# A state-space layer and three convolutions on one chip: the last read-out of the scan rearranged, a shorter second normalisation, and the third convolution's windows moved to ScalarE

## The chip, the cores and the metric

One Trainium2 chip, all eight cores. The batch holds four images of 128 channels by 128 x 128 pixels. Cores 2i and 2i+1 both take image i: each computes layers 0 to 2 for the whole image, and layer 3 for its own half of the rows (16 of 32 tiles). No data passes between cores. The metric is the device time of the slowest core in microseconds (us); the kernel before takes 2392.49 us (median of three runs, 2391.96 to 2392.53).

## The reference, cut to what matters

Each layer adds its result to its input: `x = x + layer(gn(x))`, where gn normalises over groups of four channels and the whole image.

```
layer 0: tokens = pixels; layer norm over channels; Mamba block:
   xz = xn @ W_in; causal conv of 4 taps, silu -> u; dt, B, C = u @ W_xproj; delta = softplus(dt @ W_dt + b)
   h = exp(delta*A) * h + delta*u*B    (16 states per inner channel, 256 inner channels, 16384 steps)
   y = sum over states of h * C, + u * D;  out = (y * silu(z)) @ W_out
layer 1: a grouped 3x3 conv makes, per pixel and group, a 3x3 kernel; that kernel is applied to the pixels, then a 1x1 conv
layer 2: 3x3 conv, bias, times a squeeze-excitation gate taken from the mean
layer 3: 3x3 conv + bias + a product of 16x16 low Fourier modes of image and weights
```

## The kernel before, in words

The image stays in SBUF (`xres`). Work goes in 32 tiles of 4 image rows (512 pixels). Every engine runs a program of its own, in an order written out by hand, and engines wait for each other through semaphores (`wait_ge`). In what follows L numbers are lines of the kernel before. "PE" is TensorE, "DVE" VectorE, "ACT" ScalarE, "POOL" GpSimd, "SP" SyncE, which only issues DMAs.

**Layer 0, the scan.** A tile has 8 units (2 channel halves x 4 groups of states), so there are 256 units, each of four scans of 128x512 on DVE (`scan`, L1258). One step w of `steps()` stands for one unit; `AT` (L62) gives each stage's offset. A finished scan is multiplied by C. For units 1, 3 and 5 of a tile POOL does this, with C spread by DMA; for the others DVE does (`read_out`, L1276), with C spread by a matmul on PE into bank 3, `c_ps` (`bcast_c`, L471). That bank is single: `bcast_c(q)` waits until DVE's product before it is done. Then PE sums four states each into `y_ps` (`sums`, L486, eight instructions on 32 columns), DVE multiplies y with silu(z) (`gate`, L1322), and PE projects (`project`, L525 to L532): the identity times the tile of x, then two halves of W_out, accumulated in `mid_ps[1]`. ACT copies that back into `xres` with a running sum (`keep_sum`, L874) and later takes sums of squares (`keep_squares`, L879). PE's, DVE's and ACT's orders at the end of the scan are: PE: C for the last unit (255), sums of 253 and 254, sums of 255, project(31). DVE: scans of 255, product of 254, gate 0, product of 255, gate 1.

**The norm between layers 0 and 1** (`group_norm`, L455 on PE, L752 on ACT, L1214 on DVE, `moments` L1196). DVE: sum the tiles' sums, five small steps to mean and variance of a channel; PE: average over the group (a matmul with one column); DVE: three steps; PE again for the variance; ACT: Ln and Exp; DVE: the shift, `gshift`. Then ACT writes the first window of layer 1: a row of zeros (L916) and the image rows (L917). PE forms the kernels by columns (`by_columns`, L574, three float32 matmuls, two instructions each); ACT reads them (`high_columns`, L902).

**Layers 2 and 3, fast convolution.** Per tile: a window of 6 padded rows, normalised; POOL turns it into four parts (`transform`, L1116: three instructions, L1122 with 768 columns, L1123 and L1124 with 384 each, from SBUF to SBUF); ACT rounds them (`high_products`, L969, 128x1536); DVE takes the rest (`low_products`, L1408, L1410); PE multiplies (`conv`, L646, 36 matmuls); ACT copies one product (`copy_m2`, L976); DVE combines (`outputs`, L1414, L1420 and L1424). In layer 3, PE also has `low_rows` (8 small matmuls) and a matmul of two instructions with the table `tab_b`, which waits until ACT has copied `low[p]` (L1043). DVE then writes the window three tiles ahead (L1514, `window` L1243, a 128x768 `tensor_scalar` L1241) and adds tile and image into the output buffer (`store_tile`, L1502, L1506, both inputs in SBUF); SP stores it. In layer 2 ACT writes the windows, two tiles ahead.

The order of tile t in layer 3, before:

```
PE    conv(t) | low_rows(t+1) | table(t)                  POOL  phases(t+1) | transform(t+2)
ACT   low copy(t) | copy_m2(t) | high_products(t+2)
DVE   low_products(t+1) | outputs(t) | window(t+3) | store_tile(t)
```

## Time and profile before

| | us |
|---|---|
| median of three runs | 2392.49 |
| the profiled execution, its own time | 2403.47 |
| its span, first to last instruction (core 6, the slowest) | 2401.7 |
| spans of cores 0 to 3 | 2386.5 to 2388.5 |
| spans of cores 4 to 7 | 2398.5 to 2401.7 |
| DVE busy | 2240.4 (93%) |
| POOL busy | 2041.6 (85%) |
| PE busy | 1828.8 (76%) |
| ACT busy | 1405.6 (59%) |
| scan stage on core 6 | about 80 to 1757 |
| from the scan's end into layer 1 | 1757 to 1787 |
| layer 1, layer 2 | 1787 to 2066, 2066 to 2301 |
| tiles of layer 3 | 2301 to 2402 |

The profile shows one execution. Times in its rows are microseconds from the first instruction; the second number of a row is how long the group took. The mean granted clock of PE is 0.884 to 0.887 of full speed on cores 0 to 3 and 0.868 to 0.873 on cores 4 to 7. Busy shares are averages over stages with different limits, so each edit below has to be read in its own stage.

### The profile page before, as it was taken

Reading aid. Unit: us, or ns where it says so; the run is one execution under the profiler, and the core shown is the slowest. Engines: PE = TensorE matmul, PEld = TensorE weight load, DVE = VectorE, ACT = ScalarE, POOL = GpSimd, SP = SyncE. Lnnn points to the kernel's source line nnn. Section 1 sums busy time; section 2 is a strip of 40 time slices with the busy share of each in tenths; the row PEclk is TensorE's granted clock in tenths of the full one; section 3 lists DMA queues with packets and bytes.
Section 4 is the critical chain, followed back from the end, with each engine's and each line's share of the span. In section 5 each row is a group of like instructions: output and inputs, shape, how many; then the busy total and the mean of one; then the engine's idle time right before and its main releaser. Section 6 shows DMA issues by size and latency. Waiting matters only on the chain.

```text
span 2401.7 us, 23916 instructions; the slowest of 8 cores (2386.5 to 2401.7 us)
## 1 busy us (share of the span) xinstructions
PE 1828.8 (76%) x6982; PEld 826.2 (34%) x6982; DVE 2240.4 (93%) x2231; ACT 1405.6 (59%) x2324; POOL 2041.6 (85%) x658
## 2 busy tenths in 40 slices
PE   4677887767777767777776776777569899799888
PEld 2222222222222222222222222222125555598777
DVE  4699999999999999999999999999969999799878
ACT  1666667776767777676777766676532222365422
POOL 1599998999999999999999999999949899666466
PEclk9677779888888888888888888898689999899899
DMA  5767766666777766777766777776610000000001
GB/s 165 121 113 105 105 118 112 99 101 113 120 107 121 115 97 102 124 111 108 125 106 98 108 125 108 112 124 99 105 42 0 1 0 1 1 14 13 12 27 45
DMA packets 121570, 205.31 MB, mean 85 GB/s; under 512 B 21728, under 2 KB 27104, under 8 KB 120544
## 3 DMA queue, kind: packets, MB, share of 16 engines
q1 hardware_dynamic: 120960, 203.18, 51.4%
q10 hardware_dynamic: 480, 0.60, 0.2%
q8 instruction: 56, 0.92, 0.1%
q14 instruction: 74, 0.61, 0.1%
HBM read 12.86 MB, written 4.19 MB: 7 GB/s over the span
## 4 chain that ended last, share of the span: by engine, by line
POOL 23%; PE 19%; DVE 18%; issue 15%; ACT 11%; SPq 9%; DMA 6%; ACTq 0%; POOLq 0%; DVEq 0%
PE bank L444 18%; POOL arena L1087 13%; SPq L371 8%; DVE arena L1272 5%; POOL over L1106 5%; DMA arena<-arena 5%; DVE v_part L1410 3%; ACT bank L778 3%; DVE arena L1280 3%; POOL over L1109 3%; POOL over L1112 1%; ACT L857 1%; ACT bank L860 1%; DVE arena L1420 1%; ACT arena L872 1%
## 5 line engine op out<-in xcount | busy, mean ns | idle before, releaser
L1272 DVE TENSOR_TENSOR_SCAN arena<-bank,state,arena 128x512 f32<-128x512 f32 x1024 | 1225.6, 1262 | 4.0 <-ACT bank L778 2.4
L1087 POOL TENSOR_TENSOR arena<-arena 128x2048 f32<-128x2048 f32 x254 | 1145.1, 4539 | 4.9 <-DMA arena<-arena 4.1
L778 ACT ACTIVATE bank<-arena,small 128x512 f32<-128x512 f32 x1024 | 699.4, 688 | 420.6 <-DVE arena L1272 416.2
L444 PE MATMUL bank<-arena,w_early 128*128 128x512 f32 x960 | 559.7, 709 | 60.7 <-ACT arena L835 33.6
L1097 POOL TENSOR_TENSOR arena<-arena 128x2048 f32<-128x2048 f32 x96 | 433.9, 4520 | 95.8 <-ACT state L764 94.1
L444 PE MATMUL bank<-arena,w_c 128*128 128x512 f32 x704 | 405.6, 713 | 121.6 <-DVE arena L1288 119.7
L444 PE MATMUL bank<-arena,small 128*32 128x512 f32 x2048 | 299.9, 682 | 205.9 <-DVE arena L1280 202.1
L1280 DVE TENSOR_TENSOR arena<-arena,bank 128x2048 f32<-128x2048 f32 x160 | 362.6, 2267 | 26.8 <-PE bank L444 26.8
L444 PEld LDWEIGHTS bank<-arena,w_early 128*128 128x128 f32 x960 | 200.6, 224 | 423.2 <-issue 385.0
L444 PEld LDWEIGHTS bank<-arena,w_c 128*128 128x128 f32 x704 | 157.6, 229 | 322.8 <-issue 168.9
L444 PE MATMUL bank<-v_part,w_hl 128*128 128x256 f32 x1728 | 224.0, 289 | 20.2 <-DVE v_part L1410 20.2
L444 PEld LDWEIGHTS bank<-v_part,w_hl 128*128 128x128 f32 x1728 | 214.0, 195 | 36.8 <-DVE v_part L1410 29.2
L1381 DVE TENSOR_TENSOR over<-bank,arena 128x512 f32<-128x512 f32 x288 | 185.5, 683 | 11.9 <-PE bank L444 10.7
L444 PEld LDWEIGHTS bank<-arena,small 128*32 128x32 f32 x2048 | 48.2, 114 | 417.7 <-DVE arena L1280 278.0
L1106 POOL TENSOR_TENSOR over<-over 128x1024 f32<-128x1024 f32 x62 | 147.1, 2395 | 41.4 <-DVE over L1381 41.4
L444 PE MATMUL bank<-hl,w_hl 128*128 128x512 f32 x288 | 149.2, 572 | 1.3 <-DVE over L1381 0.9
L444 PE MATMUL bank<-xres,square 128*128 128x512 f32 x64 | 53.1, 925 | 81.2 <-DVE arena L1301 80.4
L917 ACT ACTIVATE arena<-xres,small 128x768 f32<-128x768 f32 (+1 forms) x64 | 65.6, 1026 | 55.3 <-DVE over L1381 55.3
L1122 POOL TENSOR_TENSOR v_win<-arena 128x768 f32<-128x768 f32 x24 | 38.3, 1596 | 69.9 <-DVE v_part L1410 30.7
L980 ACT ACTIVATE arena<-bank 128x256 f32<-128x256 f32 x48 | 18.5, 385 | 123.9 <-PE bank L444 123.9
L444 PE MATMUL bank<-arena,square 128*128 128x512 f32 x128 | 76.2, 679 | 10.5 <-ACT arena L817 9.2
L444 PE MATMUL bank<-over,w_c 128*128 128x512 f32 x142 | 72.6, 609 | 4.9 <-DVE xres L1354 1.4
(144 smaller groups left out, 1893.2 us busy)
## 6 DMA issues: line engine op xcount, KB each, us to landing
arena<-arena SPq DMA_DIRECT2D x512, 256.0 KB, 4.7
arena<-arena SPq DMA_DIRECT2D x764, 64.0 KB, 4.0
xres<-in_x SPq DMA_DIRECT2D x7, 1024.0 KB, 16.0
out<-arena SPq DMA_DIRECT2D x16, 256.0 KB, 2.0
arena<-over SPq DMA_DIRECT2D x32, 64.0 KB
arena<-in_w SPq DMA_DIRECT2D x2, 576.0 KB, 5.8
xres<-in_x SPq DMA_DIRECT2D x2, 512.0 KB, 25.0
arena<-in_conv_rows SPq DMA_DIRECT2D x1, 512.0 KB, 25.5
```

Source lines behind the costliest of these rows:

```text
L371: sp.dma_start(dst[h][:, d, :], part).then_inc(signal[h], 16)
L444: return pe.matmul(dst, lhs, rhs, start=start, stop=stop)
L778: act.activation(da_ps[i % DA_BANKS][:, :], delta_rep[h][:, d, :], ACT.Exp, scale=a_neg[:, QUADS * k + d:QUADS * k + d + 1]).then_inc(S["d ...
L917: return act.activation(dst[:, first:last, 1:W + 1], px(t, WIN_ROWS, 1).rearrange("p (r w) -> p r w", w=W)[:, first:last, :], ACT.Identity ...
L1087: pool.tensor_tensor(chain[q % X_BUFS], du_rep[h], b_sb[g].unsqueeze(1).broadcast_to([C, QUADS, T]), ALU.mult).then_inc(S["drive_ready"], 1)
L1097: pool.tensor_tensor(x, x, c_sb[g].unsqueeze(1).broadcast_to([C, QUADS, T]), ALU.mult).then_inc(S["pprod_ready"], 1)
L1106: pool.tensor_tensor(pr[:, lo:lo + 2, :], pr[:, lo:lo + 2, :], pr[:, lo + 2:lo + 4, :], ALU.add).then_inc(S["addp_done"], 1)
L1109: pool.tensor_tensor(pr[:, 0:2, :], pr[:, 0:2, :], pr[:, 4:6, :], ALU.add).then_inc(S["addp_done"], 1)
L1272: dve.tensor_tensor_scan(x, da_ps[i % DA_BANKS][:, :], x, state[:, QUADS * k + d:QUADS * k + d + 1], ALU.mult, ALU.add).then_inc(S["scan_r ...
L1280: dve.tensor_tensor(x, x, c_ps[:, :].unsqueeze(1).broadcast_to([C, QUADS, T]), ALU.mult).then_inc(S["prod_ready"], 1)
L1381: dve.tensor_tensor(prods[p][:, k, :].rearrange("p (r w) -> p r w", r=ROWS), bank[4 + (TAPS * t + k) % BC_BANKS][:, :].rearrange("p (r w) ...
L1410: dve.tensor_tensor(v_hl[p][1], v_win[p], v_hl[p][0].bitcast(F32), ALU.subtract).then_inc(S[f"v_low{layer}"], 1)
```

## The change

Four things. (1) C for the last unit goes into `mid_ps[0]`, a bank that is free by then, right after C for unit 254; DVE's product of that unit is cut into four, and the sums of each quarter wait for that quarter alone; the identity and the first half of the last projection are issued ahead of the sums of the last unit. (2) The norm of layer 1 averages the two totals over the group at once, in one matmul of two columns; DVE then has two steps to the (negative, unscaled) variance, and ACT takes Ln of it from SBUF with a scale. (3) PE runs three matmuls whose result isn't used before that norm's matmul, and two behind it (`keep_clock`); the row of zeros of the first window is written before the norm. (4) From window 3 on, ACT writes layer 3's windows, behind `high_products`.

```diff
@@ moments, DVE
-                dve.tensor_reduce(totals, ...).then_inc(done, 1)
-                dve.tensor_scalar(mv, totals, 1.0 / (H * W), None, ALU.mult)
-                dve.tensor_tensor(dmean, mv[:, 0:1], neg_mean, ALU.add)
-                dve.tensor_scalar(neg_dmean, dmean, -1.0, None, ALU.mult)
-                dve.scalar_tensor_tensor(out=mv[:, 1:2], in0=dmean, scalar=neg_dmean, in1=mv[:, 1:2], ...)
+                dve.tensor_reduce(totals, ...).then_inc(S["mv_ready"], 1)
+                dve.wait_ge(S["gmean_ps"], 2)
+                dve.wait_ge(S["neg_ready"], 2)
+                dve.tensor_scalar(dmean, work0[:, 0:1], (H * W) ** -0.5, shift_scaled, ALU.mult, ALU.add)
+                dve.wait_ge(S["gmean_ready"], 3)
+                dve.scalar_tensor_tensor(out=gvar, in0=dmean, scalar=dmean, in1=work0[:, 1:2], op0=ALU.mult,
+                                         op1=ALU.subtract).then_inc(S["gvar_ready"], 1)
+                dve.tensor_scalar(gmean, work0[:, 0:1], 1.0 / (H * W), None, ALU.mult)
+                scale_shift(2)
@@ group_norm(0), DVE
+            dve.tensor_scalar(shift_scaled, gmean, -float((H * W) ** 0.5), None, ALU.mult)
@@ group_norm, PE
+                if layer == 1:
+                    mm(work0[:, 0:2], groupmat, totals).then_inc(S["gmean_ps"], 1)
+                    return
@@ group_norm, ACT
+                if layer == 1:
+                    act.wait_ge(S["gvar_ready"], s)
+                    act.activation(glog, gvar, ACT.Ln, bias=eps_gn, scale=-1.0 / (H * W))
@@ bcast_c, PE
-                if vectored(q):
+                if q == NUNITS - 1:
+                    pe.wait_ge(S["du0_ready"], TILES)
+                elif vectored(q):
                     pe.wait_ge(S["prod_ready"], vectored(q))
-                mm(c_ps[:, :], c_sel[:, k % GROUPS, :], dts[t % 2])
+                mm((mid_ps[0] if q == NUNITS - 1 else c_ps)[:, :], c_sel[:, k % GROUPS, :], dts[t % 2])
@@ sums, PE
+                    if q == NUNITS - 1:
+                        pe.wait_ge(S["last_prod"], d + 1)
@@ PE's steps
-                if q and not on_pool(q):
+                if q and not on_pool(q) and q < NUNITS - 1:
                     bcast_c(q)
+                if q == NUNITS - 2:
+                    bcast_c(q + 1)
...
+                if w == NUNITS:
+                    project(TILES - 1, 0)
...
-                    (identity and both halves of W_out, behind gate_done of both)
+                    if t < TILES - 1:
+                        project(t, 0)
+                    project(t, 1)
@@ behind the steps, PE
+            keep_clock(3)
             pe.wait_ge(S["kernels_in"], KERNELS_IN)
             group_norm(1)
+            keep_clock(2)
@@ ACT
+            act.activation(win[0][:, 0, 1:W + 1], ident, ACT.Copy, scale=0.0)
             group_norm(1)
@@ read_out, DVE
+                if q == NUNITS - 1:
+                    for d in range(QUADS):
+                        dve.tensor_tensor(x[:, d, :], x[:, d, :], mid_ps[0][:, :], ALU.mult).then_inc(S["last_prod"], 1)
+                    return
@@ layer 3, ACT
+            def window3(t, p):
+                act.wait_ge(S["own_rows"], OWN + 1)
+                act.wait_ge(S["v_ready3"], 3 * (t - 1))
+                act.activation(win[p][:, :, 1:W + 1], px(t, WIN_ROWS, 1)..., ACT.Identity,
+                               scale=grstd, bias=gshift).then_inc(S["win3"], 1)
                 if left == 2:
                     high_products(t + 2, p, 3)
+                if t + 3 < OWN:
+                    window3(t + 3, 1 - p)
@@ layer 3, DVE
-                if t + 3 < OWN:
-                    dve.wait_ge(S["v_ready3"], 3 * (t + 2))
-                    window(t + 3, 1 - p, "win3")
```

## Rows read from the trace of the kernel before

**Rows 1.** Timeline, scan's end: start, us, engine, line, out<-in, count, idle before

```profile
1759.65 2.04 PE L444 MATMUL bank<-arena,w_early 128*128 128x512 f32 x2 [8.04 <-DVE arena L1280]
1761.63 4.35 PE L444 MATMUL bank<-arena,small 128*32 128x512 f32 x24
...
1766.06 0.69 DVE L1322 TENSOR_TENSOR arena<-bank,arena 128x512 f32<-128x512 f32 x1 [2.04 <-PE bank L444]
...
1766.80 1.12 PE L444 MATMUL bank<-xres,square 128*128 128x512 f32 x2 [0.82 <-DVE arena L1322]
...
1767.77 1.88 PE L444 MATMUL bank<-arena,w_early 128*128 128x512 f32 x4
...
1769.68 0.60 ACT L876 ACTIVATE xres<-bank 128x512 f32<-128x512 f32 x1 [11.41 <-PE bank L444]
```

**Rows 2.** Timeline, the norm ahead of layer 1 and its first matmuls

```profile
1771.26 0.21 DVE L1198 TENSOR_REDUCE small<-tile_sums 128x2 f32<-128x64 f32 x1 [4.51 <-issue]
...
1772.46 0.56 PE L444 MATMUL bank<-small,square 128*128 128x1 f32 x2 [2.81 <-DVE small L1206]
1773.12 0.16 DVE L1227 COPY small<-bank 128x1 f32<-128x1 f32 x1 [0.81 <-PE bank L444]
...
1774.41 0.26 ACT L755 ACTIVATE small<-bank,small 128x1 f32<-128x1 f32 x1 [3.20 <-PE bank L444]
...
1775.13 0.31 ACT L916 ACTIVATE arena<-square 128x128 f32<-128x128 f32 x1 [0.23 <-DVE small L1237]
...
1775.35 1.82 ACT L917 ACTIVATE arena<-xres,small 128x640 f32<-128x640 f32 x2
...
1776.31 5.49 PE L444 MATMUL bank<-arena,w_c 128*128 128x512 f32 x6 [1.93 <-ACT arena L917]
...
1781.83 0.60 ACT L904 ACTIVATE v_part<-bank 128x512 fp32r<-128x512 f32 x1 [4.66 <-PE bank L444]
```

**Rows 3.** PE in stretches: us, busy (instructions), granted clock, DMA share, GB/s

```profile
1768.00:1770.00 2.00, 1.64 (x4) 1.00 0.00 0
...
1776.00:1781.90 5.90, 5.49 (x6) 0.50 0.82 235
```

**Rows 4.** Timeline, layer 3, where DVE and POOL meet

```profile
2344.51 0.68 DVE L1506 TENSOR_TENSOR arena<-arena,xres 128x512 f32<-128x512 f32 x1
2344.68 1.86 POOL L1122 TENSOR_TENSOR w_early<-arena 128x768 f32<-128x768 f32 x1 [1.41 <-DVE arena L1241]
2345.12 3.04 DVE L1410 TENSOR_TENSOR v_part<-v_win,v_part 128x1536 fp32r<-128x1536 f32 x1
...
2346.50 2.34 POOL L1123 TENSOR_TENSOR w_early<-arena 128x384 f32<-128x384 f32 x1
```

**Rows 5.** Timeline, the same kinds of work where they don't meet

```profile
2154.44 1.04 ACT L917 ACTIVATE arena<-xres,small 128x768 f32<-128x768 f32 x1
...
2297.50 1.49 POOL L1122 TENSOR_TENSOR v_win<-arena 128x768 f32<-128x768 f32 x1
...
2299.74 0.83 POOL L1124 TENSOR_TENSOR v_win<-arena 128x384 f32<-128x384 f32 x1
...
2388.13 1.76 DVE L1410 TENSOR_TENSOR v_part<-w_early,v_part 128x1536 fp32r<-128x1536 f32 x1 [0.72 <-ACT v_part L973]
```

**Rows 6.** Timeline, layer 3: roundings of tiles 3, 5, 15, and convolutions 2, 15

```profile
2308.89 6.96 PE L444 MATMUL bank<-v_part,w_hl 128*128 128x256 f32 x36 [3.17 <-DVE v_part L1410]
...
2310.35 1.48 ACT L973 ACTIVATE v_part<-w_early 128x1536 fp32r<-128x1536 f32 x1 [4.21 <-POOL w_early L1124]
...
2325.05 1.49 ACT L973 ACTIVATE v_part<-w_early 128x1536 fp32r<-128x1536 f32 x1 [1.65 <-POOL w_early L1124]
...
2386.61 1.49 ACT L973 ACTIVATE v_part<-w_early 128x1536 fp32r<-128x1536 f32 x1 [1.63 <-POOL w_early L1124]
...
2390.58 4.87 PE L444 MATMUL bank<-v_part,w_hl 128*128 128x256 f32 x36
...
2396.34 0.39 ACT L980 ACTIVATE arena<-bank 128x256 f32<-128x256 f32 x1 [4.61 <-PE bank L444]
```

More of the change, by code:

```diff
@@ L495, in sums, with project @@
                 m.then_inc(S["sums_done"], 1)
+            def project(t, h):
+                pe.wait_ge(S["gate_done"], HALVES * t + h + 1)
+                if h == 0:
+                    pe.wait_ge(S["du1_ready"], min(t + 3, TILES))
+                    mm(mid_ps[1][:, :], ident, px(t), stop=False)
+                m = mm(mid_ps[1][:, :], w_out[:, h, :], zs[t % ZS_BUFS][:, h, :], start=False, stop=(h == 1))
+                if h == 1:
+                    m.then_inc(S["proj_ready"], 1)
             def convolved(t, h):
@@ L526, in _ @@
                 if t is not None:
-                    pe.wait_ge(S["gate_done"], HALVES * (t + 1))
-                    pe.wait_ge(S["du1_ready"], min(t + 3, TILES))
-                    mm(mid_ps[1][:, :], ident, px(t), stop=False)
-                    for h in range(HALVES):
-                        m = mm(mid_ps[1][:, :], w_out[:, h, :], zs[t % ZS_BUFS][:, h, :], start=False, stop=(h == 1))
-                    m.then_inc(S["proj_ready"], 1)
+                    if t < TILES - 1:
+                        project(t, 0)
+                    project(t, 1)
                 t = tile_at(w, "norm_in")
@@ L753, in group_norm @@
                 s = layer + 1
-                act.wait_ge(S["gvar_ps"], s)
-                act.activation(glog, gvar_ps, ACT.Ln, bias=eps_gn).then_inc(S["glog_ready"], 1)
+                if layer == 1:
+                    act.wait_ge(S["gvar_ready"], s)
+                    act.activation(glog, gvar, ACT.Ln, bias=eps_gn, scale=-1.0 / (H * W)).then_inc(S["glog_ready"], 1)
+                else:
+                    act.wait_ge(S["gvar_ps"], s if layer == 0 else s - 1)
+                    act.activation(glog, gvar_ps, ACT.Ln, bias=eps_gn).then_inc(S["glog_ready"], 1)
                 act.wait_ge(S["glog_ready"], s)
@@ L880, in keep_squares @@
                 act.wait_ge(S["x0_upd"], t + 1)
-                act.wait_ge(S["neg_ready"], 1)
+                act.wait_ge(S["neg_ready"], 2)
                 act.wait_ge(S["xn_ready"], min(t + 4, TILES))
@@ L909, in high_kernels, with fill_window @@
                 act.activation(hl[p][:, :], bank[3][:, :], ACT.Identity, bias=b_kg).then_inc(S["kh_ready"], 1)
-            def fill_window(dst, t):
+            def fill_window(dst, t, skip_first=False):
                 first, last = int(t == 0), WIN_ROWS - int(t == TILES - 1)
                 for r in range(WIN_ROWS):
-                    if not first <= r < last:
+                    if not first <= r < last and not (skip_first and r == 0):
                         act.activation(dst[:, r, 1:W + 1], ident, ACT.Copy, scale=0.0)
@@ L1033, in _ @@
             high_products(1, 1, 3)
+            def window3(t, p):
+                act.wait_ge(S["own_rows"], OWN + 1)
+                act.wait_ge(S["v_ready3"], 3 * (t - 1))
+                act.activation(win[p][:, :, 1:W + 1], px(t, WIN_ROWS, 1).rearrange("p (r w) -> p r w", w=W),
+                               ACT.Identity, scale=grstd, bias=gshift).then_inc(S["win3"], 1)
             act.wait_ge(S["o_ps"], 1)
@@ L1196, in moments, with scale_shift @@
             def moments():
[L1197 to L1207 removed]
+                dve.tensor_reduce(totals, tile_sums[:, :, :], mybir.AxisListType.X, ALU.add).then_inc(S["mv_ready"], 1)
+                dve.wait_ge(S["gmean_ps"], 2)
+                dve.wait_ge(S["neg_ready"], 2)
+                dve.tensor_scalar(dmean, work0[:, 0:1], (H * W) ** -0.5, shift_scaled, ALU.mult,
+                                  ALU.add).then_inc(S["gmean_ready"], 1)
+                dve.wait_ge(S["gmean_ready"], 3)
+                dve.scalar_tensor_tensor(out=gvar, in0=dmean, scalar=dmean, in1=work0[:, 1:2], op0=ALU.mult,
+                                         op1=ALU.subtract).then_inc(S["gvar_ready"], 1)
+                dve.tensor_scalar(gmean, work0[:, 0:1], 1.0 / (H * W), None, ALU.mult).then_inc(S["gmean_ready"], 1)
+                scale_shift(2)
+            def scale_shift(s):
+                dve.wait_ge(S["gmean_ready"], 2 * s)
+                dve.wait_ge(S["grstd_ready"], s)
+                dve.scalar_tensor_tensor(out=gshift, in0=gmean, scalar=-1.0, in1=grstd, op0=ALU.mult,
+                                         op1=ALU.mult).then_inc(S["gshift_ready"], 1)
             def split_part(of, c):
@@ L1218, in group_norm @@
                 if layer == 1:
-                    moments()
-                else:
-                    dve.bn_aggr(mv, stats[:, :, :].rearrange("p t s -> p (t s)")).then_inc(S["mv_ready"], 1)
+                    return moments()
+                dve.bn_aggr(mv, stats[:, :, :].rearrange("p t s -> p (t s)")).then_inc(S["mv_ready"], 1)
                 if layer == 3:
@@ L1235, in group_norm @@
                     split_part(1, 2)
-                dve.wait_ge(S["grstd_ready"], s)
-                dve.scalar_tensor_tensor(out=gshift, in0=gmean, scalar=-1.0, in1=grstd, op0=ALU.mult,
-                                         op1=ALU.mult).then_inc(S["gshift_ready"], 1)
+                scale_shift(s)
             def normalise(dst, src):
```

21 lines of the change are left out of this document (6 added, 15 removed).

## The prediction

> **What bounds the kernel now.** I read the page first: DVE is busy 93% of the span, POOL 85%, PE 76%. That is an average, so I went on to the timeline of the places that the change touches. There are two, and in neither is DVE simply full.
>
> The first is the passage from the last scan into layer 1, 1757 to 1787. In [rows 1] look at what stands before each start: PE has sat idle for 8.04 us, until DVE's product of unit 254 frees C's bank. Then it does C, 24 sums, and, behind the last gate, the projection. From there the chain of waits is a single file: ACT, DVE, PE, DVE, PE, ACT, DVE, ACT, PE, ACT [rows 1, 2]. Whatever is taken from it comes off the time, as layer 1 starts with its first kernels and all 32 tiles then follow on DVE. The granted clock [rows 3] is 1.00 while PE projects, and 0.50 when it forms the first columns.
>
> The second is layer 3. Roundings (`high_products`) of tiles 5 and 15 start 61.56 us apart [rows 6]: 6.156 us a tile. DVE and POOL get in each other's way there [rows 4]: DVE's rest (L1410) takes 3.04 us and not 1.76, POOL's L1123 2.34 and not the 0.83 of its twin L1124 [rows 4, 5].
>
> **The last unit.** Between DVE's product of 254 and the last gate, PE loses C's pair (1761.63 - 1759.65 = 1.98 us) and the sums of 253 (a third of 4.35, 1.45), which move into the idle 8.04. It gains the identity and half of W_out, two pairs. At the half clock a pair is the same 1.98, so 3.96; at the full clock four instructions take 1.88 [rows 1]. Net -1.5 to +0.5. I take 0, since the pairs come in this stretch early, where the first pair of before was slow. DVE's four quarters, each like the gate's 0.69, make 2.76 against the one product's 2.3, but they start some 1.6 us sooner, as nothing waits for PE, and PE only comes to them around 1764.2. That cover gone, they would cost 0.5. Behind the gate, identity and W_out ran from 1766.80 to 1767.77 + 1.88 = 1769.65, 2.85 us. One pair is left: 1.12. **-1.7 us** (bounds -3.2 and -1.2).
>
> **The norm.** From the reduction (1771.26) to ACT's row of zeros (1775.13) is 3.87 us [rows 2]. After: reduction and hand-over 0.4; matmul to DVE 0.66 (1772.46 to 1773.12); mean 0.2; variance and hand-over 0.25; from Ln over Exp and the shift to ACT's window 0.72 (1774.41 to 1775.13). Sum 2.23, **-1.64**. The row of zeros goes ahead of it, into time in which ACT waits: 0.31, of which the next instruction hid 0.09, **-0.22**. DVE's added step for the scaled shift, at the start of the program, is one of 0.16 and beside PE's matmuls: 0 to 0.16, I take 0.
>
> PE has to be free, though. A projection's pair and three filler matmuls are eight instructions, at the full clock 0.43 each (1.88 for four, 0.17 of it the last one's end) [rows 1]. From 1766.80 they hold PE until 1770.25. ACT gets the projection at 1767.95, and the reduction starts 1.58 later (1769.68 to 1771.26), at 1769.53, so its matmul could go at 1769.93. The fillers make it **+0.32** late. At 0.86 each they would end at 1773.7, +3.8.
>
> **The clock.** If PE keeps its full clock, the six instructions of the first columns take 6 x 0.43 + 0.17 = 2.75 us, not 5.49 [rows 2]: **-2.74**. Before, the clock was 1.00 at 1768 to 1770 [rows 3] and PE then did nothing until 1772.46. Now it works from 1766.8 to 1770.7 without a stop, and the second group of fillers (four instructions, 1.72) carries it to 1772.4. ACT's window would start at 1770.25 + 1.83 = 1772.08, and the columns 0.96 later (1776.31 less 1775.35), at 1773.04, so the second fillers have 0.6 us of room. Bounds 0 and -2.74. All of this part: -1.7 - 1.64 - 0.22 + 0.32 - 2.74 = **-6.0 us**. What was late is now late by 6 us less everywhere; the loads that SP issues behind the last tile of x move with it, and their first reader is six tiles into layer 1.
>
> **Layer 3's windows.** DVE loses an instruction per tile, ACT gains one of 1.04 [rows 5]. It now stands in a ring: round tile k, write window k+1, POOL transforms k+1, round k+1. Before, DVE wrote the window a tile earlier, off that ring.
>
> How long a turn is depends on how POOL and DVE share. In [rows 4] L1122 and L1410 overlap. L1122 ends at 2346.54, L1410 at 2348.16, 1.62 later, about what it takes alone; L1123, issued at 2346.50, ends at 2348.84, 0.68 after that. I read it as strict turns: an instruction of the one waits until the other's is through. Then a turn of the ring is: rounding 1.52 with the hand-over; DVE's rest takes its turn at once, 1.62; the window (1.04) lies beside it; POOL 3.07 (2297.50 to 2299.74 + 0.83) [rows 5]; 0.03. Sum **6.24 us**, against 6.156 before, where I had hoped for PE's own 5.7 (from 2390.58 to 2396.34 [rows 6]). If nothing collided it would be 1.40 + 1.04 + 0.06 + 3.07 + 0.03 = 5.6, and PE's 5.7 would rule.
>
> The Trainium skill, "SBUF — State Buffer", section "SBUF: two separate sides", says that DVE with two SBUF inputs and GpSimd hold their shared pair as an exclusive lock for a whole instruction, and the other blocks. By that the turn is the 6.24 above and the window moved to ScalarE can't bring a tile under it; shared bandwidth would give the last rival below. The trace agrees (1.62 and 0.68).
>
> The start and the end of the layer gain. DVE's rest of tile 2 starts some 0.6 sooner (an estimate for the window instruction in front of it, from the 0.68 of the store beside it) and meets no transform, which saves 1.3 of its 3, so convolution 2 starts at about 2307.0 and not 2308.89. That one took 6.96 us in the half clock, and tile 4's rounding stood behind it in ACT's order; it no longer does. Rounding of 3 stays at 2310.4 (POOL waits for DVE's rest and its store), 4 comes at 2316.65, 5 at 2322.9, against 2325.05: -2.2. Ten turns at +0.08: +0.8, so tile 15 is rounded at 2385.3. Before, 9.73 us passed from there to the last copy, as convolution 14 was in the way; now rest and hand-overs 3.3, then 5.76: 9.06. **-2.0 us** in all. A low copy and a table matmul of tile 1 come 1 us later behind the first window; convolution 2 waits longer for its rest than for them.
>
> Sum: -6.0 - 2.0 = -8.0. The profiled execution takes 2403.47 (span 2401.7 and 1.8 around it), so 2395.5. It is 10.98 above the median of the runs; I take the same 8 off that: **2384.5 us**.
>
> **Rivals.**
> A, the store slips in. DVE's store (0.68, both inputs in SBUF) also takes turns with POOL. POOL's last instruction asks 1.52 + 1.62 + 2.24 = 5.4 us after a rounding starts. The store stands behind rounding, window, low copy, table pair, copy and outputs, 5.5 to 6 us by my estimate from rows of their kinds. Should the store come first, a turn is 0.6 longer: 12 x 0.6 = 7.2, time 2391.7. For it: so little lies between them. Against: both hang on the same rounding, so they move together.
> B, the fillers do not hold the clock, or it is already low when they start. Then they are 3.5 us in the way, and the columns gain nothing: -6.0 + 3.5 + 2.7 = 0.2, with layer 3 2390.6. For: PE rests 0.8 us for the gate just before. Against: 1.00 at 1768 to 1770, though before PE had done much more just then. Half of it, fillers fast but the clock lost later: 2387.2.
> C, slower. In layer 3 the two share, and every overlap costs POOL what it costs in [rows 4]: 1.86 + 2.34 + 0.83 = 5.03. The ring is then 1.49 + 1.04 + 5.03 + 0.1 = 7.66, 12 turns at +1.5 make 18, time 2392.5 - 6.0 + 18 - 0.7 = 2403.8. It decides from a turn of 6.85 on, where all gains are spent. For: the durations taken at face value. Against: the ends in [rows 4], each one instruction after the other.
>
> **How the numbers follow.** Forecast 0.70, A 0.11, B 0.11 (its half with it), C 0.08. Forecast's own range 2381 to 2388, from the bounds of the last unit (-1.5, +0.5), turns of 6.1 to 6.4 (-1.7, +1.9) and a clock that comes or goes elsewhere by a pair or two. The range given, 2380.5 to 2391, takes in B and leaves most of A and all of C out. A measurement can tell 0.2%, 4.8 us: under 2387.7 is faster. The forecast lies there but for 0.02, half of B with it: 0.72. A, the rest of B and of the forecast are within it: 0.19. C and a little of A: 0.09.
>
> **What would show it.** Right: the first projection's pair ahead of the last sums, one pair behind the gate and 1.9 us from gate to ACT's copy; reduction to window 2.6 us; the six column instructions in some 2.7 us at clock 1.00; roundings in layer 3 every 6.2 us with L1410 at 1.76. Wrong: a clock of 0.50 at the columns (B), a store between L1123 and L1124 and turns of 6.8 (A), L1410 at 3 us beside long transforms (C), or turns of 5.7, which would put the time near 2380.

## The result, and the profile after

The changed kernel takes 2385.26 us (median of 8 runs, 2384.42 to 2387.46) against 2392.39 for the kernel before on the same chip: ratio 0.9971, 95% interval 0.996 to 0.9982. That is 7.1 us or 0.3% less, past the 0.2% that the prediction took for the bound (the interval ends just short of it, at 0.18%), and 0.8 us above the forecast of 2384.5. In some executions of any of these kernels the cores of one die show a lower granted clock and take longer; the ratios, and the times of the experiments, leave those out.

The profiled execution of after lasted 2384.42 us; the first line of its page gives the spans of the cores.

```profile
span 2382.6 us, 23949 instructions; the slowest of 8 cores (2377.3 to 2382.6 us)
```

Both traces are cut here into the same stages on all eight cores, each between the starts of two instructions. The profiled execution of before was 11 us above its median because its cores 6 and 7 spent 1675 to 1678 us in the scan stage and the others 1666, and cores 4 and 5 were longer in layers 2 and 3; so the table takes what most cores show (the first row is the mean of eight).

| stage, us | before | after | change |
|---|---|---|---|
| DVE's product of unit 254 to the last gate | 8.2 (7.96 to 8.82) | 8.16 (7.76 to 8.56) | 0 |
| last gate to reduction | 5.20 | 3.48 | -1.72 |
| reduction to ScalarE's first window | 3.68 (4.09 on core 6) | 2.46 | -1.22 |
| window to ScalarE's reading of the first columns | 6.33 to 6.48 | 3.85 | -2.55 |
| columns to the first product of layer 1 | 5.25 | 5.25 | 0 |
| layer 1 | 282.65 | 282.0 to 283.5 | -0.6 to -0.3 on six cores, +0.8 to +0.9 on two |
| layer 2, to ScalarE's copy of the shared product | 226.3 | 225.9 to 228.0 | -0.4 on five cores, +1.0 to +1.7 on three |
| that copy to the last copy of layer 3 | 99.9 | 97.7 | -2.2 |

The four changes sum to -7.7 us. Layers 1 and 2, which the change doesn't touch, differ by 1.5 to 2 us from core to core in after, and the slowest core sets the time. In the profiled execution of before, six cores agree within 0.3 us in either layer; but the first experiment below, which has the same program up to layer 3, shows three of eight cores 1.3 to 1.8 us longer in layer 1, so the kernel before has this spread too. Where it stands is looked at in the part on the wander and in the last two experiments.

The timeline of after on core 2 (start us, us, engine, line, operation, in brackets the idle time before it) at the scan's end answers to [rows 1, 2]:

```profile
1747.15 1.94 PE L445 MATMUL bank<-arena,small 128*32 128x512 f32 x8 [1.02 <-DVE arena L1321]
...
1749.02 1.69 PE L445 MATMUL bank<-xres,square 128*128 128x512 f32 x2
1750.54 1.02 PE L445 MATMUL bank<-arena,w_early 128*128 128x512 f32 x2
1751.49 1.07 PE L445 MATMUL bank<-arena,small 128*32 128x512 f32 x8
1752.63 0.69 DVE L1363 TENSOR_TENSOR arena<-bank,arena 128x512 f32<-128x512 f32 x1 [2.54 <-PE bank L445]
1753.37 1.12 PE L445 MATMUL bank<-arena,w_early 128*128 128x512 f32 x2 [0.81 <-DVE arena L1363]
1754.34 2.74 PE L445 MATMUL bank<-square 128*128 128x512 f32 x6
1754.54 0.60 ACT L901 ACTIVATE xres<-bank 128x512 f32<-128x512 f32 x1 [8.67 <-PE bank L445]
...
1755.97 0.30 ACT L924 ACTIVATE arena<-square 128x128 f32<-128x128 f32 x1
1756.11 0.21 DVE L1231 TENSOR_REDUCE small<-tile_sums 128x2 f32<-128x64 f32 x1 [2.79 <-issue]
...
1756.91 0.28 PE L445 MATMUL bank<-small,square 128*128 128x2 f32 x2
...
1758.57 1.84 ACT L943 ACTIVATE arena<-xres,small 128x640 f32<-128x640 f32 x2 [0.31 <-DVE small L1245]
...
1759.54 2.84 PE L445 MATMUL bank<-arena,w_c 128*128 128x512 f32 x6 [0.53 <-ACT arena L943]
1762.42 0.60 ACT L930 ACTIVATE v_part<-bank 128x512 fp32r<-128x512 f32 x1 [2.02 <-PE bank L445]
```

Ahead of the gate (L1363) PE does the sums of 254, the two pairs of the projection and the sums of 255. Behind it one pair of 1.12 is left on PE (two instructions where [rows 1] had six), and ScalarE copies 1.91 us after the gate's start. The fillers (bank<-square) stand where PE rested, the row of zeros (L924) is out of the chain, one matmul of two columns takes the place of two hand-overs, and the first columns take 2.84 and not 5.49 [rows 2]. PE is idle for 0.53 us ahead of them, where it was for 1.93. In stretches (us, busy, granted clock, DMA share, GB/s), the answer to [rows 3]:

```profile
1755.00:1757.00 2.00, 2.00 (x7) 1.00 0.00 0
1757.00:1759.00 2.00, 2.00 (x7) 1.00 0.70 194
1759.00:1761.00 2.00, 1.47 (x5) 1.00 1.01 353
1761.00:1763.00 2.00, 1.39 (x4) 1.00 0.94 285
```

The granted clock is at its upper level throughout, and the columns of before had the lower one.

One turn of layer 3 on the same core, in the middle of the layer, answers to [rows 4]:

```profile
2336.16 1.49 ACT L999 ACTIVATE v_part<-v_win 128x1536 fp32r<-128x1536 f32 x1 [2.06 <-POOL v_win L1158]
2337.55 1.01 ACT L1064 ACTIVATE arena<-xres,small 128x768 f32<-128x768 f32 x1
2337.68 1.76 DVE L1451 TENSOR_TENSOR v_part<-v_win,v_part 128x1536 fp32r<-128x1536 f32 x1 [1.01 <-ACT v_part L999]
...
2338.64 2.14 POOL L1156 TENSOR_TENSOR w_early<-arena 128x768 f32<-128x768 f32 x1 [1.87 <-ACT arena L1064]
...
2340.74 0.83 POOL L1157 TENSOR_TENSOR w_early<-arena 128x384 f32<-128x384 f32 x1
...
2341.54 0.82 POOL L1158 TENSOR_TENSOR w_early<-arena 128x384 f32<-128x384 f32 x1
2342.05 0.85 DVE L1547 TENSOR_TENSOR arena<-arena,xres 128x512 f32<-128x512 f32 x1
2342.32 0.68 POOL L1183 TENSOR_TENSOR arena<-arena,ones 128x32 f32<-128x32 f32 x1
2342.39 1.49 ACT L999 ACTIVATE v_part<-w_early 128x1536 fp32r<-128x1536 f32 x1 [2.06 <-POOL w_early L1158]
```

The ring is closed: rounding, window, POOL's three transforms, rounding, 6.23 us later. All idle times name the member before. DVE's rest takes 1.76 and not 3.04; the one long transform (2.14 where 1.49 is its own time, [rows 5]) is the one that DVE's rest overlaps, and it ends 1.34 us behind it.

### The profile page after: what moved, and what is told of

It is laid out like the page before. It is cut to its first block, busy times and chain, and to the rows that moved or that the text cites. A ratio compares the mean times of both kernels' runs of the same rounds, so it can differ in the third digit from the quotient of the medians.

```text
span 2382.6 us, 23949 instructions; the slowest of 8 cores (2377.3 to 2382.6 us)
## 1 busy us (share of the span) xinstructions
PE 1800.5 (76%) x6990; PEld 820.7 (34%) x6990; DVE 2219.6 (93%) x2218; ACT 1416.8 (59%) x2337; POOL 2028.6 (85%) x658
## 4 chain that ended last, share of the span: by engine, by line
POOL 25%; issue 16%; PE 15%; DVE 15%; ACT 13%; SPq 9%; DMA 6%; ACTq 0%; POOLq 0%; DVEq 0%
PE bank L445 15%; POOL arena L1121 14%; SPq L372 9%; DVE arena L1309 5%; POOL over L1140 5%; DMA arena<-arena 5%; ACT bank L803 3%; DVE arena L1321 3%; POOL over L1143 3%; DVE v_part L1451 2%; ACT L882 1%; POOL over L1146 1%; ACT bank L885 1%; ACT arena L897 1%; ACT L808 1%
## 5 line engine op out<-in xcount | busy, mean ns | idle before, releaser
L445 PE MATMUL bank<-arena,w_early 128*128 128x512 f32 x960 | 544.3, 691 | 60.6 <-ACT arena L860 37.1
L445 PE MATMUL bank<-arena,w_c 128*128 128x512 f32 x704 | 394.2, 695 | 120.8 <-DVE arena L1329 120.3
L445 PE MATMUL bank<-arena,small 128*32 128x512 f32 x2048 | 294.2, 670 | 216.6 <-DVE arena L1321 207.5
L445 PE MATMUL bank<-v_part,w_hl 128*128 128x256 f32 x1728 | 226.4, 291 | 13.9 <-DVE v_part L1451 13.7
L1156 POOL TENSOR_TENSOR w_early<-arena 128x768 f32<-128x768 f32 x24 | 41.2, 1716 | 46.4 <-DVE v_part L1451 30.8
```

The lines of the kernel that those rows point to most:

```text
L445: return pe.matmul(dst, lhs, rhs, start=start, stop=stop)
L1156: pool.tensor_tensor(v_win[p][:, 0:2, :, :], first, third, ALU.subtract)
```

## The experiments

All kernels are the changed one with one edit, except the first, which is the kernel before with one part of the change. Times stand against the kernel before run on the same chip in between.

### Layer 3

**Only the window moved to ScalarE** (nothing of the passage):

```diff
 # kernel before, tile3 of ScalarE, behind high_products(t + 2, p, 3)
+                if t + 3 < OWN:
+                    window3(t + 3, 1 - p)
 # tile3 of DVE
-                if t + 3 < OWN:
-                    dve.wait_ge(S["v_ready3"], 3 * (t + 2))
-                    window(t + 3, 1 - p, "win3")
```

> The kernel before, with ScalarE writing layer 3's windows from the third on and nothing else changed. My theory (a ring of rounding, DVE's rest, POOL's transform in turns, 6.24 us a tile, with gains only at the layer's start and end): -2.2 us against the kernel before, as in the changed kernel, roundings 6.24 us apart, the passage into layer 1 unchanged. Rival 1, the gain in layer 3 needs the rest of the change (another phase of the clock as layer 3 starts): 0 to +1. Rival 2, the instruction taken off DVE is what counts (0.6 us times 13): -7 us.

Measured: 2390.13 us, ratio 0.9997 (0.9984 to 1.001). The copy of the shared product to the last copy took 97.7 us as in after, the passage what it took before (5.20, 3.68 to 3.81, 6.04 to 6.49). So the 2.2 us of layer 3 belong to this part alone, and it does nothing ahead of layer 3; in the whole time 2 us can't be told from none here.

**The window ahead of the low copy.** In the changed kernel window3 of tile t + 3 stands behind the rounding of t + 2. Put first in the loop body, it is written a turn sooner:

```diff
             def tile3(t, p, seen, left):
+                if t + 3 < OWN:
+                    window3(t + 3, 1 - p)
                 act.wait_ge(S["low_ps"], t + 1)
 ...
-                if t + 3 < OWN:
-                    window3(t + 3, 1 - p)
```

> The changed kernel, with ScalarE writing window t+3 first thing in tile t, ahead of the low copy, the copy and the rounding of tile t+2, so that the window no longer waits for a rounding. My theory: the ring is what sets 6.24 us; broken, PE's own work is next, 5.7 us a tile, and the layer ends about 13 x 0.5 = 6 us sooner than in the changed kernel (2379), with POOL's transform ready before it is needed. Rival, POOL and DVE are full between them, whatever the order (transform 3.07 + rest 1.62 + store 0.6 of turns, and waits between): 6.2 us a tile, no gain. Rival, the low copy and with it the table matmul come 1 us later behind the window: +0.5 a tile.

Measured: 2378.13 us, ratio 0.9939 (0.9926 to 0.9951); layer 3 took 91.95 us and not 97.7. Its turn, timeline of core 2:

```profile
2332.55 1.01 ACT L1064 ACTIVATE arena<-xres,small 128x768 f32<-128x768 f32 x1
...
2333.62 1.75 DVE L1451 TENSOR_TENSOR v_part<-w_early,v_part 128x1536 fp32r<-128x1536 f32 x1
...
2335.51 1.48 POOL L1156 TENSOR_TENSOR w_early<-arena 128x768 f32<-128x768 f32 x1 [2.44 <-DVE v_part L1451]
...
2336.60 0.39 ACT L1006 ACTIVATE arena<-bank 128x256 f32<-128x256 f32 x1 [2.87 <-PE bank L445]
2336.88 1.48 ACT L999 ACTIVATE v_part<-v_win 128x1536 fp32r<-128x1536 f32 x1
```

POOL now waits for DVE's rest (it reads the buffer that the transform writes) and not for the window, ScalarE for PE, and PE for nobody: a turn is 5.71 us, PE's own work. Nothing was taken away and no engine does less; the window only left the ring. That settles that the ring, and no engine's load, set the 6.23.

**The window written twice** (the second copy waits for the first, the transform for the second):

```diff
+                act.activation(win[p][...], px(t, ...), ACT.Identity, scale=grstd, bias=gshift).then_inc(S["twice"], 1)
+                act.wait_ge(S["twice"], t - 2)
                 act.activation(win[p][...], px(t, ...), ACT.Identity, scale=grstd, bias=gshift).then_inc(S["win3"], 1)
```

> The changed kernel, where ScalarE writes each of its layer 3 windows twice, the second behind a wait for the first. That is about 1.1 us more of ScalarE between a rounding and POOL's transform. My theory: the window lies beside DVE's rest in the turn (1.04 beside 1.62), so most of the addition is hidden: a turn is 1.40 + 2.05 + 0.06 + 3.07 + 0.03 = 6.6 us and not 6.24, in all +4 to +5 us against the changed kernel. Rival, POOL and DVE do not take turns and the 6.24 us have the window in them in full: turn 7.3 us, +13 us. Rival, another bound than the ring sets 6.24: no change.

Measured: roundings 6.64 us apart, layer 3 102.35 us and not 97.7, so 4.65 of the change's 7.7 us are spent. The whole is 2392.49, ratio 0.9998 (0.9979 to 1.0016), no difference to the kernel before; with 4 us to either side, the interval is too wide for the 3 us that the stages leave. Timeline of core 0:

```profile
2313.03 1.01 ACT L1064 ACTIVATE arena<-xres,small 128x768 f32<-128x768 f32 x1
2313.16 1.76 DVE L1454 TENSOR_TENSOR v_part<-v_win,v_part 128x1536 fp32r<-128x1536 f32 x1 [0.50 <-ACT v_part L999]
...
2314.08 1.03 ACT L1067 ACTIVATE arena<-xres,small 128x768 f32<-128x768 f32 x1
...
2315.18 1.48 POOL L1159 TENSOR_TENSOR w_early<-arena 128x768 f32<-128x768 f32 x1 [3.38 <-ACT arena L1067]
```

An added 1.05 us costs 0.41. The rest is what lay hidden: in after the window is through 0.88 us before DVE's rest (2338.56, 2339.44), and POOL's first transform gets on only as that rest ends. Now the rest (to 2314.92) is over before the second window (to 2315.11), the transform meets nothing and takes 1.48. A window of which each added microsecond lengthened the turn by one would have brought 7.3 us.

### The fillers

**No fillers** (`keep_clock(3)` and the second `keep_clock(2)` taken out):

> The changed kernel without the five filler matmuls around the norm of layer 1. My theory (the clock is what they hold): the six instructions of the first columns run at clock 0.50 and take 5.5 us, from window to their reading 6.4 and not 3.85 us, while the norm loses its wait for PE, from reduction to window 2.1 and not 2.46: +2.2 us against the changed kernel. Rival, the clock stays up without them, as PE now projects later and rests for a shorter time: -0.4 us.

Measured: 2388.91 us, ratio 0.9988 (0.9977 to 1.0). Reduction to window 2.09 and not 2.46, window to columns 6.26 to 6.50 and not 3.85. PE on core 0, stretches and timeline:

```profile
1758.00:1760.00 2.00, 0.79 (x1) 0.50 0.89 309
```

```profile
1756.51 0.35 PE L445 MATMUL bank<-small,square 128*128 128x2 f32 x2 [1.97 <-DVE small L1229]
1759.21 5.25 PE L445 MATMUL bank<-arena,w_c 128*128 128x512 f32 x6 [2.35 <-ACT arena L941]
```

Idle for 1.97 and then 2.35 us, PE is back at the lower clock and the six matmuls take 5.25. So the fillers are worth 2.5 us in the columns and cost 0.37 ahead of the window.

**Two fillers in the first group** instead of three:

> The changed kernel with two filler matmuls ahead of the norm's matmul, not three. My theory: the third only makes PE late (reduction to window 2.46 us); with two it is free in time, 2.1 us, and the clock still holds to the columns: -0.4 us. Rival, one filler less lets the clock fall on some cores: columns 6.3 us there and not 3.85, +2 us.

Measured: 2386.24 us, ratio 0.9965 (0.9953 to 0.9977); reduction to window 2.09 on all cores, columns 3.85 as before. The third filler is the whole of the 0.37: in the rows of after the group is through at about 1757, and the norm's matmul (1756.91) starts as it ends, 0.80 us behind the reduction's start and not 0.4.

**The first group only**:

```diff
             group_norm(1)
-            keep_clock(2)
```

> The changed kernel without the two filler matmuls behind the norm's matmul. PE then rests some 2.2 us before the first columns. My theory: the first three hold the clock at the start of the columns on most cores, but it falls on some during them, so window to reading is between 3.85 and 5 us, +0.5 us at most in the metric. Rival, the second two are what holds it: 5 to 6.4 us on every core, +2 us. Rival, none of the two matters: 3.85 everywhere, 0.

Measured: 2386.84 us, ratio 0.9968 (0.9953 to 0.9983), from three executions at 2386.6 to 2387.1 us. Window to columns is 3.85 on core 3 and 5.26 to 5.45 on the seven others. PE's timeline on core 0, then on core 3:

```profile
1759.32 4.32 PE L445 MATMUL bank<-arena,w_c 128*128 128x512 f32 x6 [2.35 <-ACT arena L942]
```

```profile
1761.38 2.84 PE L445 MATMUL bank<-arena,w_c 128*128 128x512 f32 x6 [2.35 <-ACT arena L942]
```

The same rest of 2.35 us, and the clock falls within the six matmuls (granted 0.84 from 1759.5 to 1761, then 0.50) on one core and stays at 1.00 on the other. Whether it falls isn't settled by the kernel's own timing alone; with the second group in place, in after and in every other run that has it, the stage is 3.85 us on all eight cores.

### The last unit

**The projection in one piece behind the last gate**, with the split product and C in the free bank kept:

```diff
-                if w == NUNITS:
-                    project(TILES - 1, 0)
 ...
-                    if t < TILES - 1:
-                        project(t, 0)
+                    project(t, 0)
                     project(t, 1)
```

> The changed kernel with the last projection in one piece behind both gates again; early C and the product in four stay. My theory, that PE's own work is the bound from DVE's product of unit 254 to the end of the projection: the two pairs leave the stretch ahead of the gate (gate 1.7 to 2 us sooner after that product, 6.2 to 6.6 us and not 8.2) and come back behind it (gate to reduction 5.2 and not 3.48), sum 0 within 0.5. Rival, the gate waits for DVE's quarters or the chain there has slack: gate unchanged, +1.7 us.

Measured: 2387.18 us, ratio 0.9976 (0.9958 to 0.9994). Timeline of core 2:

```profile
1751.60 1.12 PE L445 MATMUL bank<-xres,square 128*128 128x512 f32 x2
1751.71 0.69 DVE L1360 TENSOR_TENSOR arena<-bank,arena 128x512 f32<-128x512 f32 x1 [1.49 <-PE bank L445]
1752.56 1.88 PE L445 MATMUL bank<-arena,w_early 128*128 128x512 f32 x4
```

The gate came at 6.8 us (6.38 to 7.17) behind the product of 254 and not 8.16, and gate to reduction took 4.35 and not 3.48 (5.20 before): 1.4 gained, 0.87 lost, where the prediction's working (2.85 against 1.12 behind the gate) has 1.7 lost. This variant is thus some 0.5 us shorter than the change in this stage, too little for the whole time to show. The reason: in the changed kernel PE's work bounds this stretch, and the two matmul pairs in front of the last sums (identity and half of W_out) hold these up; and `project(31, 0)` waits for gate 0 alone, so its identity pair runs under gate 1 at no cost. The pairs take 2.45 to 3.26 us there and only 1.4 came back, as the last sums, which then follow at once, take 2.4 to 3.2 us to the gate and not 1.13: they wait for DVE's quarters and run in part at the granted clock of 0.50.

**The identity still earlier**, in the idle time ahead of unit 254's sums, the two halves of W_out behind their gates (and the window ahead of the low copy, as above):

```diff
                 if q == NUNITS - 2:
                     bcast_c(q + 1)
+                    pe.wait_ge(S["x0_upd"], TILES - 1)
+                    pe.wait_ge(S["du1_ready"], TILES)
+                    mm(mid_ps[1][:, :], ident, px(TILES - 1), stop=False)
 ... # project(31, 0), now without the identity, behind the last sums
```

> The kernel with the early window (the run before of that name), and the last projection in another order: the identity's pair far ahead, in PE's idle time behind C for the last unit, the first half of W_out behind the last sums, where PE otherwise rests for the gate, the second half behind the gate. My theory (PE's own work is the bound here, and the rest at the gate holds one pair): from DVE's product of 254 to the gate 6.3 to 6.6 us and not 8.2, gate to reduction 3.48 as in the changed kernel, so -1.6 us against the early window alone: 2376.8. Rival, DVE's quarters become the bound, gate no sooner than 6.8: -1.3 at best. Rival, PE has done less by the gate and is at the half clock longer: -0.5 or nothing.

Measured: gate at 6.73 to 7.25 us on all cores (the 6.8 that the rival with DVE's quarters named), gate to reduction 3.49 on seven cores and 3.69 on one, so 1.4 us less in the stage than in after. The whole is 2379.58 us, ratio 0.9938 (0.9923 to 0.9952), against 0.9939 of the variant without this edit: no gain. The stage table says where it went: layer 1 took 282.7 on most cores where that variant had 282.05 (0.65 of it at the tile behind DVE's mixing of weights, see below), and layer 2 226.4 where it had 225.9 (284.4 and 228.2 on core 1). Of 1.4 us, 1.15 came back as later work, in stages that the edit doesn't touch.

### The wander in layers 1 and 2

The steps between ScalarE's roundings of the per-pixel kernels (layer 1) show one place of the difference: the tile at which DVE mixes the second layer's weights for 7 us, and the tile behind it.

| step, us | before | after | identity early | with fillers (below) |
|---|---|---|---|---|
| the tile of the mixing | 15.5 | 15.5 | 15.5 | 14.9 |
| the tile behind | 9.5 to 9.7 | 8.86 to 10.36 | 9.5 to 9.9 | 8.12 to 8.16 |
| the three tiles after that | 8.15 | 8.15 | 8.15 | 8.15 |

Later steps are alike in all kernels (8.4, then 8.5). The kernel with the identity early, core 1, PE's stretches and its timeline at the mixing:

```profile
1844.00:1846.00 2.00, 0.00 (x0) 0.65 0.02 4
1846.00:1848.00 2.00, 1.00 (x2) 0.50 0.00 0
```

```profile
1847.00 1.65 PE L445 MATMUL bank<-v_part 128*128 128x512 f32 x3 [6.43 <-DVE v_part L1383]
```

PE rests 6.43 us and comes back at half the clock, with a tile to feed; this it does on every core.

The longer layer 1 of this core (284.4 us) has another place, behind the last rounding. From there to DVE's last product of the layer it is 13.4 us on 67 of the 80 cores of before, after and the experiments up to here, and 15.1 on 13 of them, this one too. PE's timeline at that place, core 1 and then core 0:

```profile
2035.31 1.67 PE L445 MATMUL bank<-over,w_c 128*128 128x512 f32 x2 [1.36 <-DVE xres L1395]
```

```profile
2037.51 1.12 PE L445 MATMUL bank<-over,w_c 128*128 128x512 f32 x2 [1.35 <-DVE xres L1395]
```

PE has rested 1.35 us on every one of the 80 cores there. In the 3 us from these matmuls' start the granted clock is 0.53 to 0.57 on all of the 13 cores and 1.00 on all of the 67.

**Fillers in the rests at both mixings**, on top of the last variant, with two and not three ahead of the norm; none is put at the end of layer 1:

```diff
                     if left and k in JOIN_AT:
+                        if t == W2_AT + 3 and k == JOIN_AT[1]:
+                            pe.wait_ge(S["x1_upd"], t)
+                            for _ in range(6):
+                                mm(bank[1 - p][:, :], ident, square[:, :])
                         join_columns(t + 1, JOIN_AT.index(k))
 ... # layer 2, tile W3_AT + 3: one of 384 columns ahead of turn_rows and one behind dft_rows
+                        mm(bank[0][:, C:T], ident, square[:, C:T])
```

> The last variant (window ahead of the low copy, identity early) with two fillers instead of three ahead of the norm, six filler matmuls on PE in the 6.4 us in which it waits for DVE's mixing of the second layer's weights (layer 1, tile 9), and one of 384 columns before and one behind the row transposes of tile 9 in layer 2, where it waits 0.8 and 0.66 us. Theory, the clock fall behind the mixing makes the spread from core to core: the step between kernel roundings at tile 10 is at most 8.9 us on all eight cores (8.86, 9.5 or 10.34 before), layer 1 takes 281.9 to 282.2 us on every core, the step of tile 9 in layer 2 is 7.1 us and not 8.5, layer 2 takes 225.9 to 226.2 on every core; reduction to window 2.1; slowest core some 1.5 to 2 us sooner than in the last variant, time 2376 to 2378.5, ratio 0.992 to 0.9935. Rival 1, the longer tiles come from DVE and POOL in each other's way and not from the clock: the spread of 1.5 to 2 us stays in both layers, PE's clock at 1.00 beside it, and the time stays at 2380. Rival 2, the clock falls elsewhere in place of here (the granted clock 1.00 at the mixing, the spread moved to another tile): 2379 to 2380.5. Rival 3, the fillers are in the way: each too many puts 0.86 us on layer 1 or 0.6 on layer 2 on all cores.

Measured: 2376.57 us, ratio 0.9933 (0.9919 to 0.9947). Core 0, PE's stretches and PE's rows alone:

```profile
1844.00:1846.00 2.00, 2.00 (x6) 1.00 0.01 4
1846.00:1848.00 2.00, 0.72 (x3) 1.00 0.00 0
```

```profile
1841.02 5.31 PE L445 MATMUL bank<-square 128*128 128x512 f32 x12
1847.61 0.98 PE L445 MATMUL bank<-v_part 128*128 128x512 f32 x3 [1.28 <-DVE v_part L1394]
```

Layer 1 is 280.9 to 281.2 us on all eight cores, 1.0 us under the best core of any kernel without these fillers (281.96), and the spread is gone: the lucky cores too had lost something at the mixing. The longer end of layer 1 came on none of these eight cores, nor on the eight of the next run; with 13 of 80 before, that may be chance. In layer 2 the step at the mixing is 7.04 to 7.07 on all cores (8.57 on the unlucky core of the variant before). But layer 2 as a whole took 227.2 to 227.9 on seven cores and 225.9 on one: the difference now stands in the second step of the layer, 6.7 to 6.9 us and 5.7 on that one. The theory held for the two places that got fillers, and the rival that the fall shows up elsewhere held for the second step of layer 2.

**Fillers also at the starts of layers 2 and 3**: two ahead of the second norm, four ahead of convolution 0, two ahead of the last row transposes, three between the third norm and the spectrum, two ahead of the table matmul of layer 3's tile 1. Each is a loop like this one, into a bank that nobody reads just then:

```diff
             mm(work1[:, 0:1], se_w2, se_mid).then_inc(S["se2_ps"], 1)
+            for _ in range(4):
+                mm(bank[7][:, :], ident, square[:, :])
```

> The last variant (fillers at both weight mixings) with filler matmuls also in PE's rests at the starts of layers 2 and 3: two ahead of the second layer's norm (idle 2.63 us), four between the two squeeze matmuls and convolution 0 (idle 6.42), two ahead of the last row transposes of layer 2 (2.64), three between the third norm and the spectrum (3.85, until a DMA lands), two ahead of the table matmul of layer 3's tile 1 (2.57). Before, PE ran convolution 0 of layer 2, the first half of the spectrum's 64 matmuls (10.2 us in all) and convolution 2 of layer 3 (6.6 us) at a granted clock of 0.50. Theory, the clock is what spreads and lengthens these three places: the second rounding step of layer 2, 5.7 to 6.9 us, comes to at most 5.3; the spectrum to 6 to 7 us, and ScalarE's base copies come 2 to 4 us sooner; convolution 2 of layer 3 takes 4.6; layer 1's last product to ScalarE's copy of the shared product 222 to 225 us (225.9 to 227.9 before), layer 3 behind it 90 to 91.1 on all cores; the spread between cores in these stages falls under 0.5 us. Time 2370 to 2373.5, ratio 0.9905 to 0.992. Rival 1, behind the spectrum ScalarE's rounding and DVE's low part of the transformed tiles hold the end and not PE: only layer 2's start and the spread gain, time 2374 to 2376. Rival 2, fillers that start at the half clock last 1.7 us each and are in the way of what follows: convolution 0 and the spectrum start 1 to 2 us later and gain nothing, time 2377 to 2379.

Measured: 2371.5 us (five executions, 2370.24 to 2382.54), ratio 0.9906 (0.9886 to 0.9926). The second step of layer 2 is 4.54 us on every core and layer 2 223.4 to 224.6; layer 3 is 90.48 (101.9 on cores 0 and 1, at a lower mean clock). PE's timeline of core 4, the fillers and the spectrum behind them, and convolution 2 of layer 3:

```profile
2241.06 5.47 PE L445 MATMUL bank<-square 128*128 128x512 f32 x6
2246.32 7.73 PE L445 MATMUL bank<-arena 128*128 128x96 f32 x64
...
2279.48 4.58 PE L445 MATMUL bank<-v_part,w_hl 128*128 128x256 f32 x36 [0.53 <-DVE v_part L1474]
```

The spectrum and convolution 2 in the kernel with fillers at the mixings alone, core 0:

```profile
2249.12 10.22 PE L445 MATMUL bank<-arena 128*128 128x96 f32 x64 [3.85 <-DMA arena<-over]
...
2284.74 6.59 PE L445 MATMUL bank<-v_part,w_hl 128*128 128x256 f32 x36
```

Convolution 2 gained the 2 us expected. At the spectrum the expectation was too high: the three fillers began at the lower clock (5.47 us for six instructions), held PE until the spectrum began, and for its first matmuls the clock was still down (0.69 in its first 2 us); from the norm's second matmul (2240.61, 2244.68) to its end it is 13.44 us against 14.66, a gain of 1.2 and not 2 to 4. This version is faster than the kernel before and the changed one, and so is the changed kernel with nothing but its window put ahead of the low copy (0.9939, with an interval clear of the change's 0.996 to 0.9982).

## Why the prediction was right, step by step

**The last unit, -1.7: right in size, its first half in part by luck.** Gate to reduction lost 1.72. Between the product of 254 and the gate nothing changed (8.2, 8.16), as forecast. But that 0 was the difference of 3.43 us that leave this stretch and 1.9 to 4.0 that come in, and the rows have a third term, which the prediction left out. What left was 3.5 to 3.7 us, the pairs that came are 2.45 to 3.26; and the sums of unit 254, 0.86 to 0.90 us at the full clock on six cores of before (1.61 on core 6, which the prediction read), now stand ahead of PE's other work and take 1.87 at the granted clock of 0.50. That 1.0 us closes the sum. DVE's quarters did not bound the changed kernel; they are next in line, as the two experiments there show, where neither pair stands ahead of the last sums and the gate came 1.4 us sooner and no more.

**The norm and its fillers: -1.22 on seven cores, where -1.54 was forecast** (-1.64, -0.22 and +0.32). The step that missed is the term of the norm: the stage after was sized well (2.46 us; 4.09 less 1.54 makes 2.55), but the stage before was read from core 6 alone, where it was 4.09 us; the other seven show 3.68. On core 6 the granted clock had fallen to 0.50 before the norm's first matmul, on core 0 it was still 1.00 there, and from each of the norm's two matmuls to its reader it was 0.66 and 0.62 us and not 0.46 and 0.42. The 0.66 that the prediction took over from that core for after was too long (0.32 measured). The way from Ln to the window was taken 0.12 too short. The late 0.32 of the fillers was measured at 0.37.

**The clock, -2.74: right**, -2.55 in the stage; the six instructions took 2.84 us where 2.75 was put down. The fillers are its cause, and the second group is needed on seven of eight cores. Rival B needed a clock that falls in spite of them; without them it fell.

**Layer 3, -2.0: right**, -2.2, and so are the parts along the layer: roundings 3 to 5 came 2.24 us closer (forecast 2.2), the ten turns from 5 to 15 gave back 0.8 (0.8), and the end from rounding 15 was 0.93 shorter (0.67); the step from rounding 2 to 3, which the forecast left alone, was 0.15 longer. The turn of 6.24 came out at 6.23, but its parts are 1.52, 1.76, 2.92 and 0.03 where 1.52, 1.62, 3.07 and 0.03 were put down: DVE's rest goes undisturbed and POOL's first transform, begun 0.8 us before it ends, is 0.14 us ahead of its own time. Rival A (the store slips in) stayed 0.5 us away: DVE asks at 2342.05, POOL's last transform began at 2341.54, and the store then ran into POOL's next small one (0.68 where that one takes 0.24 undisturbed in the variant with the early window). Rival C asked for turns of 7.66 and DVE's rest at 3 us. The Trainium skill, "SBUF — State Buffer", section "SBUF: two separate sides", has a DVE instruction with two SBUF inputs and a GpSimd instruction that reads SBUF lock their shared pair for the whole of either. The trace agrees to 0.14 us: from the end of DVE's rest to the end of POOL's first transform it is 1.34 us, 1.48 being what the transform takes alone.

**The rest.** The four stages sum to -7.7 and the forecast to -8.0. The median fell by 7.1: the slowest of eight cores is taken, and the draw in layers 1 and 2 is of 1.5 to 2 us. It went both ways in after: five cores gained another 0.7 to 1.0 us there, core 3 lost 1.1, and cores 2 and 5 lost 1.9. The forecast did not mention this draw; it took the whole of a stage's gain as a gain of the time, so that its total came out within 0.8 us is in part luck. For the identity-early kernel that would have been wrong by 1.4 us.

## What to carry to other kernels

When an operation moves to an engine with free time, look at what its new place makes it wait for and who waits for it: the window on ScalarE gained 2.2 us inside a ring of three engines and 8 us once it was written a turn earlier, at the same load. Where PE rests ahead of work that others wait for and comes back at the lower clock (here rests of 1.97 and 2.35 us, and of 6.43), a few matmuls into a free bank are worth the difference between the two clocks of what follows; count them so that they end before the real input is there, and start them while the clock is still up. A stage that got shorter is worth its gain only if the stages behind it don't draw from a spread of the same size, so look at every core's stages, not at the total.

## What the runs showed of the hardware that was not expected

- The same program gets a different granted clock at the same place from core to core: after the same idle 2.35 us, 1.00 on one core and a fall in the midst of six matmuls on seven. In layer 1 the cores differ by up to 1.5 us behind the rest at the mixing, a difference that 5.3 us of matmuls of no use took away, and by 1.7 at the layer's end, where after the same rest of 1.35 us 67 of 80 cores go on at 1.00 and 13 fall to a mean of 0.53 to 0.57.
- A clock that is held in one rest can come down in another: with the rests of both mixings filled, the second step of layer 2 was longer on seven cores (6.7 to 6.9 us for 5.6 to 7.0 before). Why the phase moved so is not settled by these runs.
- Fillers that begin at the lower clock are slow themselves: six instructions took 5.47 us at the spectrum, where twelve took 5.31 at the mixing.
